# Second and third small attention: the second score product with keys on partitions, and the maximum as two operand rows

## What was changed

Layers 2 and 3 call a new function. All projections of the four batches are made first, their results go to DRAM, and every batch's values stay in SBUF. The main loop then goes over 16 groups G (one batch, four heads, all 256 queries), one group being as much as eight tiles of before. In step G it makes the scores of group G with queries on partitions for the maximum alone; the negated maxima of group G - 1 are turned by a matmul into 8 rows of 128 queries, split into a high and a low part, and sent by four DMAs into rows 49 and 50 of the query stack, against rows of ones in the key stack; and for group G - 2 the scores are made a second time, keys on partitions, 51 rows, so that ScalarE can take the exponential straight from PSUM into the operand of the value product. Two heads stand at rows 0 and 64 of the stacks. Four stacks rotate.

```diff
--- before.py
+++ after.py
@@ -1384,6 +1384,538 @@
...
+class Masked:
+    def __init__(self, name, keys, scale):
+        self.name, self.SK, self.scale = name, keys, scale
+        self.KT = keys // P
+        self.U = self.KT // 2
+        self.NS = 4 * self.U
...
+        self.PW = keys if keys <= 512 else keys // 2
+        self.parts = keys // self.PW
...
+        order = [("x", 0), ("x", 1)]
+        for b in range(B):
+            order += [("q", b)] + [("k", b, kk, seg) for kk in range(KD) for seg in segs]
+            order += [("v", b, c) for c in range(self.KT // 2)] + ([("x", b + 2)] if b + 2 < B else [])
+        self.chunks = order
+        self.n_chunk = {x: n for n, x in enumerate(order)}
+        self.segs = segs
...
+M2 = Masked("l2", 512, 0.25)
+M3 = Masked("l3", 768, 1.0 / 16)
+NH, HD, H8 = 16, 16, 8
+ROWS_S, ROWS_T = 49, 51
+NG = 4 * B
+def key_masked_attention(nc, sh, L, k_src, weights, cols_dram, rows_dram, mask_dram, gate_dram, dest):
...
+        q_stack = [sb(f"q_stack{i}", [P, 2, Q], FP32R) for i in range(4)]
+        k_stack = [sb(f"k_stack{i}", [P, 2, SK], FP32R) for i in range(4)]
+        values = sb("values", [P, B, KT, NH, 32])
+        pt = [sb(f"pt{i}", [P, 4, 2, Q]) for i in range(2)]
...
+        neg_max = sb("neg_max", [P, 2, 8])
+        shift = [s[0:8, 0, 0:P] for s in x_t]
...
+        q_rows = nc.dram_tensor(L.name + "_q_rows", (B, KD, 3 * HD * H8, Q), FP32).ap()
+        k_rows = nc.dram_tensor(L.name + "_k_rows", (B, KD, ROWS_S * H8, SK), FP32).ap()
...
+        head_order = (0, 2, 1, 3)
+        pair_of = lambda h: (h // 2 * 64, h % 2)
+        unit = lambda G, u: G * U + u
+        av_slots = {4 * (i // 2) + 5 + 2 * (i % 2): i for i in range(KT)}
...
+        @block.sync
+        def _(sp):
+            def load_stacks(G):
+                b, kk, h8 = G // 4, G // 2 % 2, G % 2 * 4
+                if G % 4 == 0:
+                    sp.wait_ge(q_stored, (b + 1) * 48)
+                if G % 2 == 0:
+                    sp.wait_ge(k_stored[kk], (b + 1) * 48 * len(L.segs))
+                if G >= 4:
+                    sp.wait_ge(st_done, (G - 3) * NS)
+                for half in range(2):
+                    at = h8 + 2 * half
+                    sp.dma_start(k_stack[G % 4][half * 64:half * 64 + ROWS_S, :, :].bitcast(FP32),
+                                 k_rows[b, kk].rearrange("(r h) k -> r h k", h=H8)[:, at:at + 2, :]).then_inc(stack_loaded[G % 4], 16)
+                    sp.dma_start(q_stack[G % 4][half * 64:half * 64 + 3 * HD, :, :].bitcast(FP32),
+                                 q_rows[b, kk].rearrange("(r h) q -> r h q", h=H8)[:, at:at + 2, :]).then_inc(stack_loaded[G % 4], 16)
+            def load_shift(G):
+                sp.wait_ge(shift_ready, G + 1)
+                for half in range(2):
+                    for n in range(2):
+                        row = half * 64 + ROWS_S + n
+                        sp.dma_start(q_stack[G % 4][row:row + 1, :, :].bitcast(FP32),
+                                     shift[n][half * 4:half * 4 + 4, :].bitcast(FP32)).then_inc(shift_loaded, 16)
+            sp.dma_start(w_raw[:], weights.rearrange("(k p) w -> p k w", p=P)).then_inc(weights_loaded, 16)
+            sp.dma_start(mask_raw, mask_dram).then_inc(mask_loaded, 16)
+            sp.wait_ge(mask_ready, 2)
+            for kk in range(KD):
+                sp.dma_start(k_rows[:, kk, 3 * HD * H8:, :], mask_bias.broadcast_to([B, H8, SK])).then_inc(mask_stored, 16)
+            sp.wait_ge(mask_stored, 32)
+            sp.wait_ge(setup_done, 8)
+            for b in range(B):
+                sp.wait_ge(chunk_used, L.n_chunk["q", b] + 1)
+                for r in range(3):
+                    sp.dma_start(q_rows[b, :, r * P:(r + 1) * P, :].rearrange("k p q -> p k q"),
+                                 q_part[r // 2][:].bitcast(FP32)).then_inc(q_stored, 16)
+                for kk in range(KD):
+                    for seg in L.segs:
+                        _, at, n = seg
+                        sp.wait_ge(chunk_used, L.n_chunk["k", b, kk, seg] + 1)
+                        for r in range(3):
+                            sp.dma_start(k_rows[b, kk, r * P:(r + 1) * P, at:at + n],
+                                         k_part[r % 2][:, kk, at:at + n].bitcast(FP32)).then_inc(k_stored[kk], 16)
+                if b == 0:
+                    for G in range(3):
+                        load_stacks(G)
+            for G in range(NG):
+                load_shift(G)
+                if G + 3 < NG:
+                    load_stacks(G + 3)
...
+            def scores(G, i):
+                pair, qt = i // 2, i % 2
+                n = G * 4 + i
+                if i == 0:
+                    pe.wait_ge(stack_loaded[G % 4], (G // 4 + 1) * 64)
+                if L.parts == 1:
+                    if n >= 2:
+                        pe.wait_ge(max_done, n - 1)
+                    for half in range(2):
+                        at = slice(half * 64, half * 64 + ROWS_S)
+                        pe.matmul(s_pair(n)[:, half, :], q_stack[G % 4][at, pair, qt * P:(qt + 1) * P],
+                                  k_stack[G % 4][at, pair, :], start=True, stop=True).then_inc(scores_done, 1)
+                else:
+                    for half in range(2):
+                        at = slice(half * 64, half * 64 + ROWS_S)
+                        if n >= 1:
+                            pe.wait_ge(max_done, 2 * n + half - 1)
+                        for c in range(2):
+                            last = pe.matmul(sh.bank[half][:, c, 0:PW], q_stack[G % 4][at, pair, qt * P:(qt + 1) * P],
+                                             k_stack[G % 4][at, pair, c * PW:(c + 1) * PW], start=True, stop=True)
+                        last.then_inc(scores_done, 1)
+            def shift_rows(G):
+                pe.wait_ge(max_done, (G + 1) * NSC)
+                bank_free(pe, ("shift", G))
+                pe.matmul(shift_bank(G), neg_max[:, G % 2, :], sh.ident[:], start=True, stop=True).then_inc(shift_turned, 1)
+            def scores_turned(G, s):
+                u, h = s // 4, head_order[s % 4]
+                base, pair = pair_of(h)
+                if s == 0:
+                    pe.wait_ge(shift_loaded, (G + 1) * 64)
+                bank_free(pe, ("st", G, s))
+                rows_of = slice(base, base + ROWS_T)
+                for k in range(2):
+                    at = slice((2 * u + k) * P, (2 * u + k + 1) * P)
+                    last = pe.matmul(t_bank(("st", G, s))[:, k * Q:(k + 1) * Q], k_stack[G % 4][rows_of, pair, at],
+                                     q_stack[G % 4][rows_of, pair, :], start=True, stop=True)
+                last.then_inc(st_done, 1)
+            def av(G, i):
+                pe.wait_ge(exp_done, G * NS + (i // 2 + 1) * 4)
+                if i == 0 and G > 0:
+                    pe.wait_ge(av_copied, G)
+                for h in range(4):
+                    last = pe.matmul(av_bank[h * 32:(h + 1) * 32, :], values[:, G // 4, i, G % 4 * 4 + h, :],
+                                     pt[unit(G, i // 2) % 3][:, h, i % 2, :], start=i == 0, stop=i == KT - 1)
+                last.then_inc(av_done, 1)
+            def back(G):
+                pe.wait_ge(av_copied, G + 1)
+                bank_free(pe, ("back", G))
+                for qt in range(QT):
+                    last = pe.transpose(back_bank(G)[:, qt * P:(qt + 1) * P], av_sb[:, qt * P:(qt + 1) * P], sh.ident[:])
+                last.then_inc(back_done, 1)
...
+            for n in range(N_CHUNKS):
+                chunk(n)
+            pe.wait_ge(chunk_used, N_CHUNKS)
+            pe.wait_ge(values_blank, 2 * B)
+            pair_slots = {0: 0, 2: 1, 4: 2, 6: 3} if L.parts == 1 else {0: 0, 3: 1, 6: 2, 9: 3}
+            for G in range(NG + 4):
+                for s in range(NS):
+                    if 0 <= G - 2 < NG:
+                        scores_turned(G - 2, s)
+                    if G < NG and s in pair_slots:
+                        scores(G, pair_slots[s])
+                    for late in range(2):
+                        if s + late * NS in av_slots and 0 <= G - 2 - late < NG:
+                            av(G - 2 - late, av_slots[s + late * NS])
+                    if s == 2 and 0 <= G - 1 < NG:
+                        shift_rows(G - 1)
+                    if s == 5 and 0 <= G - 3 < NG:
+                        back(G - 3)
+                    if s == NS - 1 and 0 <= G - 3 < NG and (G - 3) % 4 == 3:
+                        turn((G - 3) // 4)
+                    if s == 3 and 0 <= G - 4 < NG and (G - 4) % 4 == 3:
+                        outward((G - 4) // 4)
...
+            def exp(G, s):
+                u, h = s // 4, head_order[s % 4]
+                act.wait_ge(st_done, G * NS + s + 1)
+                n = unit(G, u)
+                if n >= 3:
+                    act.wait_ge(av_done, (n - 2) * 2)
+                if n == 0:
+                    act.wait_ge(mask_ready, 2)
```

(55 more changed lines are left out.)

287 lines of the change are left out of this document (added).

## The computation

```python
# layer 2: 512 keys
a = _layer_norm(audio_kv, ln_gamma, ln_beta)
Q, K, V = heads(x @ Wq.T), heads(a @ Wk.T), heads(a @ Wv.T)
scores = einsum('bhtd,bhsd->bhts', Q, K) * HEAD_DIM ** (-0.5)
scores = where(mask[:, None, None, :], scores, -inf)
out = einsum('bhts,bhsd->bhtd', softmax(scores), V)
x = x + tanh(gate) * (merged(out) @ Wo.T)

# layer 3: 512 context keys and the 256 queries themselves, 768 keys
h = concatenate([ctx, x], axis=1)
q = heads(x @ q_w + q_b); kmat, v = heads(h @ kv_w + kv_b)
attn = einsum('bkhd,bnhd->bhkn', q, kmat) / 16
attn = softmax(where(concat(mask, ones)[:, None, None, :], attn, -inf))
out = merged(einsum('bhkn,bnhd->bkhd', attn, v)) @ out_w + out_b + x
# then a norm, an MLP with gelu, and the residual
```

## Baseline

| what | us |
| --- | --- |
| median of three runs | 2225.08 |
| span of the profiled execution | 2221.8 |
| layer 2, from its first score tile (about 1650) to its last transposes (about 1826) | about 176 |
| layer 3, from its first score tile (about 1867) to its last transposes (about 2146) | about 279 |
| busy in the whole span: TensorE, VectorE, ScalarE, GpSimd | 1953.6, 1581.0, 1289.0, 548.1 |

### One profiled run, no edit

One profiled execution on the slowest core, in us unless ns is written; L12 is line 12 of the kernel. 1 busy time (PEld: TensorE's weight loads), 2 busy tenths in 40 slices (PEclk: granted clock), 3 DMA queues, 4 the chain that ended last, 5 costly groups with the idle time before them and its releaser, 6 DMA issues. The chain is left out here.

```text
span 2221.8 us, 52851 instructions
## 1 busy us (share of the span) xinstructions
PE 1953.6 (88%) x16584; PEld 1682.1 (76%) x16584; DVE 1581.0 (71%) x4169; ACT 1289.0 (58%) x2688; POOL 548.1 (25%) x979
## 2 busy tenths in 40 slices
PE   4999999999689999999979699999449985888868
PEld 3888898988578989888867577777337774777757
DVE  5766766767566767766765598798748884787765
ACT  2655555655255555655543488688337773766652
POOL 2444444444134444444431000000120002000001
PEclk7999999999799999999989799999769997999999
DMA  5000000000000000000010311110145415434320
GB/s 190 24 18 19 19 14 19 19 5 20 17 6 21 15 19 19 9 16 19 20 41 1 107 32 55 56 33 17 43 124 125 125 34 148 86 94 88 72 56 19
DMA packets 60090, 103.87 MB, mean 47 GB/s; under 512 B 8770, under 2 KB 32776, under 8 KB 59156
## 3 DMA queue, kind: packets, MB, share of 16 engines
q1 hardware_dynamic: 58916, 101.04, 16.4%
q10 hardware_dynamic: 1008, 0.70, 0.1%
HBM read 66.82 MB, written 18.87 MB: 39 GB/s over the span
## 5 line engine op out<-in xcount | busy, mean ns | idle before, releaser
L356 POOL TENSOR_TENSOR probs<-probs,denom 128x512 f32<-128x512 f32 x256 | 266.4, 1040 | 503.9 <-DVE denom L694 501.6
L683 DVE CUSTOM_DVE_ANT_0 junk<-bank,zeros,lk_pair 128x512 f32<-128x512 f32 x256 | 189.8, 746 | 43.6 <-PE bank L41 40.6
L1187 ACT ACTIVATE l1probs<-l1probs,l1neg_max 128x512 f32<-128x512 f32 x256 | 183.7, 722 | 50.5 <-DVE l1neg_max L1289 48.8
L571 ACT ACTIVATE probs<-bank,neg_max 128x512 f32<-128x512 f32 x256 | 176.0, 687 | 61.1 <-DVE neg_max L683 61.0
L1289 DVE CUSTOM_DVE_ANT_0 l1probs<-bank,l1mask 128x512 f32<-128x512 f32 x256 | 175.0, 686 | 33.4 <-PE bank L1083 27.4
L700 DVE TENSOR_TENSOR pt_lo<-bank,pt_hi 128x512 fp32r<-128x512 f32 x256 | 172.4, 674 | 6.5 <-ACT pt_hi L584 6.5
L584 ACT ACTIVATE pt_hi<-bank 128x512 fp32r<-128x512 f32 x256 | 152.4, 595 | 35.9 <-PE bank L466 35.9
L1094 PE MATMUL bank<-ident,l1probs 128*128 128x128 f32 x1024 | 161.1, 280 | 9.2 <-ACT l1probs L1187 6.1
L1289 DVE CUSTOM_DVE_ANT_1 l3probs<-bank,l3zeros 128x768 f32<-128x768 f32 x128 | 122.2, 955 | 60.0 <-PE bank L1083 57.5
L39 PE MATMUL bank<-pt_hi,v_hi 128*128 128x256 f32 x512 | 153.9, 300 | 7.9 <-DVE xs L670 5.7
L1094 PEld LDWEIGHTS bank<-ident,l1probs 128*128 128x128 f32 x1024 | 122.1, 143 | 41.5 <-issue 15.7
(11 more groups left out here) (378 smaller groups left out, 6045.3 us busy)
## 6 DMA issues: line engine op xcount, KB each, us to landing
raw<-in_packs_dram SPq DMA_DIRECT2D x17, 768.0 KB, 4.1
l3k_stack<-l_k_rows SPq DMA_DIRECT2D x48, 192.0 KB
l2k_stack<-l_k_rows SPq DMA_DIRECT2D x48, 128.0 KB
raw<-in_packs_dram SPq DMA_DIRECT2D x17, 277.0 KB, 2.7
wq_all<-in_wq_dram SPq DMA_DIRECT2D x2, 2048.0 KB, 8.0
l1q_stack<-l_q_rows SPq DMA_DIRECT2D x96, 32.0 KB
l2q_stack<-l_q_rows SPq DMA_DIRECT2D x48, 64.0 KB
l3q_stack<-l_q_rows SPq DMA_DIRECT2D x48, 64.0 KB
```

Of the source, the lines that this page charges most:

```text
L356: pool.tensor_tensor(probs[:, g % NPB, :], probs[:, g % NPB, :], denom[:, g % NPB:g % NPB + 1].broadcast_to([P, S]), ALU.mult)\
L571: act.activation(probs[:, g % NPB, :], s_bank(g), ACT.Exp, bias=neg_max[:, at], scale=SC0, accum_out=total[:, at]).then_inc(exp_ready, 1)
L683: dve.tensor_tensor_reduce(out=junk[:, g % 2, :], in0=s_bank(g), in1=zeros[:].broadcast_to([P, S]), scale=-SC0, scalar=lk_pair[:, b * QT + ...
L1187: act.activation(to, to, ACT.Exp, bias=at, scale=-1.0).then_inc(exp_ready, 1)
```

## On the chip

The edit cost 3.4% of the run time.

The changed kernel took 2300.8 us (median; 2293.0 to 2305.5) against 2225.6 us: a ratio of 1.0341, interval 1.0317 to 1.0364. It is 75 us slower, where 78 us of gain were forecast.

What follows compares the result with a forecast made beforehand. Three engines shared the work almost evenly; after the change a chain of about 8 us per group would bound layer 2 and about match layer 3's work. Loops 137 us less, fronts 61 more: 2147 us, 2080 to 2205 in 8 of 10.

Steps and rivals of the forecast that it cites:

- 78 us of gain were forecast: Whole kernel: 137 us less in the loops minus 61 us of longer fronts, about 76 to 80 us gained; faster 0.88.
- TensorE swaps transposes for a second score product and stays below the other engines: Main loops of layers 2 and 3: TensorE's work per group stays below VectorE's 5.9 and 8.5 us.
- VectorE's 5.9 and 8.5 us per group: Layers 2 and 3: maxima at no more than 0.955 us per 768 columns, with VectorE's small work.
- A group takes 8 and 9.4 us: Loops of layers 2 and 3: 128 and 150 us, plus 22 and 26 us of filling and draining.
- the range forecast: Time of the whole kernel: 2080 to 2205 us in 8 of 10 cases, around 2147 us.
- 137 had been forecast: Both loops together: 30 us less in layer 2 and 107 us less in layer 3.
- The four DMAs of the shift set the period: Per group, chain of maxima, turning, split, four DMAs, products: about 8 us, above layer 2's work, about layer 3's.
- The fronts grow by 23 and 38 us: Ahead of the loops of layers 2 and 3: projections of three more batches and first stacks add 61 us.
- 220 had been estimated: Fronts of both layers: estimated DMA rate of 220 GB/s, where the fronts before moved 150 GB/s.
- The slower way: Both loops: stack loads queue ahead of four small DMAs, 12 us per group, 2255 us; slower in any way 0.09.

## Looking back

### Why the prediction was wrong

The main cause: in the loops of both attentions TensorE's granted clock was near 1.2 GHz (mean 0.53 and 0.59 of full speed) where the kernel before had 2.4 (0.99), because the two score products, now most of its work, use only 49 and 51 of 128 rows. At that clock TensorE binds the loops. With the same matmuls on all 128 rows, nothing else changed in their number, columns or waits, the clock was 1.00 and 0.99 and the kernel took 2213.2 us instead of 2300.8: 88 us, more than the 75 us by which the change is slower. With 65 rows instead of 128 the clock was 0.52 and 0.55 and the time 2367.1 us.

- *TensorE swaps transposes for a second score product and stays below the other engines.* This step failed. It put TensorE below VectorE's 5.9 and 8.5 us per group without a sum of its own, and took the clock of the kernel before for granted. Near 1.2 GHz TensorE is busy 139.78 of 156 us of one loop and 197.45 of 225 of the other, while VectorE and ScalarE, whose work did shrink as forecast (maximum 952 ns for 768 columns, exponential 597 ns), wait for it. On all rows at full clock TensorE is still the busiest: in the fastest run, with VectorE's short jobs put first as well, 90.02 of 97 us and 125.62 of 130, which is 7.9 and 10.9 us per group (busy time that is in part pipelined). Half-row products through a whole loop at full clock were not measured.
- *A group takes 8 and 9.4 us.* It took 12.1 and 16.2. At full clock, on all rows, it took 9.4 and 13.5: so the term was also too small without the clock. Part of what was missing lay in VectorE's program order. Its division of the finished heads and the low part of the shift stood behind maxima of 1.0 to 1.2 us each, and TensorE, in order, behind them. With these two jobs put ahead of the maxima as well, the kernel took 2168.4 us at 8.5 and 11.3 us per group. That lies inside the range forecast, but no credit to it: it is another kernel, which mixes the scores of two heads. The two loops together took 475 us before, 489 after the change, 406 with all rows and 361 with the order: 114 us less than before, where 137 had been forecast. The missing 23 us lie in the third attention (84.6 us less, 107 forecast; in the second 29.8 and 30). What makes them up was not tried; TensorE's work on all rows, 10.9 us per group there against a forecast period of 9.4, is the candidate that the trace shows.
- *The four DMAs of the shift set the period.* Wrong. Leaving them and their waits out took the change from 2300.8 to 2289.9 us, and the kernel on all rows from 2213.2 to 2206.4, neither clear of noise.
- *The fronts grow by 23 and 38 us* for the projections of all batches. Near: 22.9 and 32.6 us, from 28.1 to 51.0 and from 31.2 to 63.8, with 194 and 245 GB/s moved in them where 220 had been estimated.
- *The slower way: 12 us per group from stack loads queued ahead of the shift, 2255 us.* The 12.1 us of the second attention agree by luck; the third took 16.2, the kernel 2300.8, and the mechanism was another: with the four DMAs left out a group still took 11.4 and 15.7 us.

Gaps in TensorE's work don't explain the low clock by themselves. With extra matmuls on all rows put in, it was busy 346.56 of 350 us in the third attention at a clock of 0.53, and the kernel took 2501.9 us. Yet where the clock had risen among half-row products, it fell again after a wait for VectorE: in the changed kernel after one of 1.64 us, with the extra matmuls after one of 0.99 us. On all rows it stayed at 1.00 through one of 1.42 us. Whether VectorE's short jobs put first would keep the clock up on half rows was not tried. How many rows would do, in which of the two products, and why two full-row matmuls ahead of every pair of half-row ones didn't do, stays open.

### What to carry to other kernels

When a change puts most of TensorE's work on a part of its rows, don't carry over matmul durations measured at 2.4 GHz: price the loop at 1.2 GHz as well, and after the first run look at the granted clock of that stretch before anything else. Two half-row products side by side can be slower than the same two on all rows one after the other: here a group took 2.7 us more in each attention. And where one engine works in order, put the short jobs that another engine stops for ahead of the long ones: that alone was worth 45 us in the kernel on all rows, which ran at full clock.

### What the runs showed of the hardware

- TensorE stayed at 1.2 GHz for most of 350 us in which it was busy 346.56 us (mean clock 0.53, and 0.50 in four stretches of 50 us), with two full-row matmuls ahead of every two half-row ones of the second product.
- The same loop can run at either level: with that filler the second attention ran at 0.50 from 1700 to 1784 us and at 1.00 from 1788 us to the end of its loop at 1909, with the same instructions per group. The rise came in the middle of the twelve full-row matmuls of a batch's projection. Such projections raised the clock elsewhere too, and it fell back; why it held here was not found.
- Products on 65 rows did not by themselves mean a low clock: the kernel before has them in both loops at 0.99 to 1.00, there beside transposes on 128 rows. With 65 rows in both products and no transposes of the scores it was 0.52 and 0.55.
- A loop can start at 1.2 GHz and leave it or not: after the same front, the second attention on 128 rows was at 0.75 from 1684 to 1700 us and at 1.00 from 1703 to 1820 us, and the one on 49 and 51 rows at 0.50 from 1684 to 1720 us.
